# A decoder kernel on one core: first keys and values of the cross attention made inside the last self-attention round, output products in groups of two slots

## The diff under test

The key projections of batch 0 move into the last self-attention round, behind its scores; those of batch 1 and the values of batch 0 follow behind the value products of that round, and the first ten score products with their maxima stand between the query products. The float and split keys (`kf`, `kp`) leave the arena and lie over the first mixture's weights (`FW`), which are now loaded when the last keys are through. The two key stacks lie over tiles that the last round gives up earlier. VectorE makes the split of batch 0 behind the softmax, GpSimd takes the last round's query residuals as well, and the split itself is now a subtraction, a copy and a subtraction. The load of the middle weights moves behind the context load of batch 2. In the loop, keys are projected at slots 0, 4 and 8 instead of 0, 3 and 6, and the output products of two slots are issued together at odd slots, with a third buffer for the exponentials.

```diff
-K_AT, V_AT, SHIFT_AT = (0, 3, 6), (1, 4, 7), (9, 10)
+K_AT, V_AT, SHIFT_AT = (0, 4, 8), (2, 6, 7), (9, 10)
...
+        FW = sb("FW", [128, 2 * E * F0])
+        FW1 = FW[:, 0:E * F0].rearrange("p (e h) -> p e h", e=E)
+        FW2 = FW[:, E * F0:2 * E * F0].rearrange("p (a d) -> p a d", d=D)
...
         place[0] = work
-        kf, kr, kp = take(THIRDS, KC), take(KC), take(THIRDS, 3, KC, dt=bf16)
-        KS = [take(XG, SK, dt=bf16)]
-        PX = [take(XG, XQ) for _ in range(2)]
+        kf = FW[:, 0:THIRDS * KC].rearrange("p (a n) -> p a n", a=THIRDS)
+        kp = FW[:, THIRDS * KC:THIRDS * KC * 5 // 2].bitcast(bf16).rearrange("p (a c n) -> p a c n", a=THIRDS, c=3)
+        KS = []
+        for _ in (0, 1):
+            start = place[0]
...
         MX, CM, CB = take(XG, THIRDS), take(XG), take(XG, dt=bf16)
         assert place[0] <= q_work, (place[0], q_work)
+        place[0] = q_work + 2 * XG * TILE
+        PX = [take(XG, XQ)]
         place[0] = q_work
-        KS.append(take(XG, SK, dt=bf16))
+        PX += [take(XG, XQ) for _ in range(2)]
+        assert place[0] <= q_work + 2 * XG * TILE
+        place[0] = attn_end
...
-            ops.tensor_tensor(kr, kf[:, n, :], kp[:, n, 0, :], ALU.subtract).then_inc(cross_r1, 1)
-            ops.tensor_tensor(kp[:, n, 1, :], kf[:, n, :], kp[:, n, 0, :], ALU.subtract).then_inc(cross_k2, 1)
+            ops.tensor_tensor(kf[:, n, :], kf[:, n, :], kp[:, n, 0, :], ALU.subtract).then_inc(cross_r1, 1)
             engine.wait_ge(cross_r1, at)
+            apart(engine)
+            ops.tensor_copy(kp[:, n, 1, :], kf[:, n, :]).then_inc(cross_k2, 1)
             engine.wait_ge(cross_k2, at)
-            ops.tensor_tensor(kp[:, n, 2, :], kr, kp[:, n, 1, :], ALU.subtract).then_inc(cross_k3, 1)
+            ops.tensor_tensor(kp[:, n, 2, :], kf[:, n, :], kp[:, n, 1, :], ALU.subtract).then_inc(cross_k3, 1)
...
-            sp.wait_ge(attn_stack, PAIRS)
+            sp.wait_ge(attn_pv, PAIRS)
             sp.wait_ge(load_ones, 16)
             sp.dma_start(KS[0][SHIFT:SHIFT + 1], ones_scratch).then_inc(load_ones, 16)
-            for dst, src in ((MWQ, m_wq), (MWKV, m_wkv), (MWO, m_wo.rearrange("(j p) d -> p j d", p=128)),
-                             (GW, g_w), (LW, l_w), (FB2[0:E, :], f_b2), (RWQ, r_wq)):
-                sp.dma_start(dst, src).then_inc(load_middle_w, 16)
...
-            sp.wait_ge(attn_qstack, PAIRS)
+            sp.wait_ge(attn_proj, PAIRS)
...
             load_ctx(2, 0)
+            sp.wait_ge(attn_stack, PAIRS)
+            for dst, src in ((MWQ, m_wq), (MWKV, m_wkv), (MWO, m_wo.rearrange("(j p) d -> p j d", p=128)),
+                             (GW, g_w), (LW, l_w), (FB2[0:E, :], f_b2), (RWQ, r_wq)):
+                sp.dma_start(dst, src).then_inc(load_middle_w, 16)
             with sp.Fori(0, PAIRS - 2) as p:
                 cross(2 * p, 0)
                 cross(2 * p + 1, 1)
             cross(B - 4, 0)
             cross(B - 3, 1, more=False)
+            for dst, src in ((FW1, f_w1.rearrange("e p h -> p e h")),
+                             (FW2, f_w2.rearrange("e (j p) d -> p (e j) d", p=128))):
+                sp.dma_start(dst, src).then_inc(load_middle_w, 16)
...
+            def project_k(turn, u, n, at=7):
+
+                pe.wait_ge((cross_ctx0, cross_ctx1)[u], 16 * (turn + 1))
+                mm(ps[:, at, 0:KC], XWK[:, :], CX[u][:, n * KC:(n + 1) * KC]).then_inc(cross_k_proj, 1)
+
...
+            def first_scores(b, u, q, opening=False):
...
+                mm(ps[0:XQ, 5 - q % 2 if opening else 5 + q % 2, 0:KC], QS[0:STACK, b, h, :], KS[u][0:STACK, h, n * KC:(n + 1) * KC])\
+                    .then_inc(cross_smax, 1)
...
+                else:
+                    for n, at in enumerate((0, 1, 4)):
+                        project_k(0, 0, n, at)
                 for u in (0, 1):
                     pe.wait_ge(attn_probs, 2 * i + u + 1)
+                    if last:
+                        pe.wait_ge(cross_kf, 2 + u)
                     transposed(u, [P[:, u, 2 * j:2 * j + 2, :].rearrange("p a b -> p (a b)") for j in range(8)],
                                bank(u, 0, 2)).then_inc(attn_probsT, 1)
...
-                pe.wait_ge(load_rest_w, 176)
+                if last:
+                    project_k(0, 1, 0, 0)
+                    project_v(0, 0, 0, 1)
+                    project_k(0, 1, 1, 4)
+                    project_v(0, 0, 1, 5)
+                pe.wait_ge(load_rest_w, 144)
                 for u in (0, 1):
                     pe.wait_ge(attn_o, 2 * i + u + 1)
...
                     ins.then_inc(attn_proj, 1)
                 if not last:
                     values(i + 1)
+                else:
+                    pe.wait_ge(cross_kf, THIRDS + 1)
+                    project_k(0, 1, 2, 0)
+                    pe.wait_ge(cross_v, 1)
+                    project_v(0, 0, 2, 1)
+                    pe.wait_ge(attn_qstack, 2)
+                    pe.wait_ge(cross_v, 2)
+                    first_scores(0, 0, 0, True)
+                    pe.wait_ge(cross_kf, THIRDS + 2)
+                    first_scores(0, 0, 1, True)
                 pe.wait_ge(attn_normed2, i + 1)
                 for u in (0, 1):
...
                     for n in range(XG):
                         ins = mm(bank(u, 2, 2)[0:STACK, n * TILE:(n + 1) * TILE], WQS[:, n, :], XNT[:, u, :])
                     ins.then_inc(attn_stack, 1)
+                    if last:
+                        for q in (4 * u + 2, 4 * u + 3, 4 * u + 4, 4 * u + 5):
+                            first_scores(0, 0, q, True)
...
                 if kt == 0:
                     pe.wait_ge(cross_shifted, 2 * b + 2)
+                elif kt % 2 == 1 and kt > 1:
+                    pe.wait_ge(cross_probs, KT * b + kt - 1)
                 for h in range(XG):
                     ins = mm(ps[0:KN, 2 * (kt % 2) + h // 4, (h % 4) * XQ:(h % 4 + 1) * XQ],
...
-                             VX[u][0:KN, kt, h * VW:h * VW + 32], PX[kt % 2][0:KN, h, :],
+                             VX[u][0:KN, kt, h * VW:h * VW + 32], PX[kt % 3][0:KN, h, :],
...
                         if next_too if ahead == 1 else second_too:
                             first_scores(b + ahead, (u + ahead) % 2, q)
-                    if kt > 0:
-                        outputs(b, u, kt - 1)
                     if second_too and kt in K_AT:
                         n = K_AT.index(kt)
                         if n:
-                            pe.wait_ge(cross_v, THIRDS * (b + 1) + n)
+                            pe.wait_ge(cross_v, THIRDS * (b + 1) + (n if n == 1 else THIRDS))
                         project_k(turn + 1, u, n)
                     if next_too and kt in V_AT:
                         n = V_AT.index(kt)
-                        if second_too:
+                        if n == THIRDS - 1:
+                            pe.wait_ge(cross_v, THIRDS * (b + 1) + n)
+                        elif second_too:
                             pe.wait_ge(cross_kf, THIRDS * (b + 2) + n + 1)
                         elif n:
                             pe.wait_ge(cross_v, THIRDS * (b + 1) + n)
                         project_v(b + 1, 1 - u, n)
                     if next_too and kt in SHIFT_AT:
                         half = SHIFT_AT.index(kt)
-                        if half == 0:
+                        if half == 0 and second_too:
+                            pe.wait_ge(cross_kf, THIRDS * (b + 3))
+                        elif half == 0:
                             pe.wait_ge(cross_v, THIRDS * (b + 2))
                         shift_row(b + 1, half)
+                    if kt % 2 == 1:
+                        if kt > 1:
+                            outputs(b, u, kt - 2)
+                        outputs(b, u, kt - 1)
                     if not next_too:
...
                 if next_too:
                     pe.wait_ge(load_ones, 48)
+                    pe.wait_ge(attn_qstack, PAIRS)
                     scores(b + 1, 1 - u, 0)
                 outputs(b, u, KT - 1)
-            pe.wait_ge(attn_qf, PAIRS + 2)
-            for n in range(THIRDS):
-                if n:
-                    pe.wait_ge(cross_kf, n)
-                project_k(0, 0, n)
-            for n in range(THIRDS):
-                pe.wait_ge(cross_kf, THIRDS + n)
-                if n:
-                    pe.wait_ge(cross_v, n)
-                project_v(0, 0, n)
-                pe.wait_ge(cross_v, n + 1)
-                project_k(0, 1, n)
-                pe.wait_ge(attn_qstack, PAIRS)
-                for q in range(n * XG, (n + 1) * XG):
-                    first_scores(0, 0, q)
+            for q in range(10, THIRDS * XG):
+                first_scores(0, 0, q, True)
             for q in range(2 * AHEAD):
                 first_scores(1, 1, q)
-            pe.wait_ge(cross_kf, 2 * THIRDS)
             for half in (0, 1):
                 shift_row(0, half)
             pe.wait_ge(load_ones, 32)
+            pe.wait_ge(cross_kf, 2 * THIRDS)
```

(133 more changed lines are left out.)

## What the kernel has to compute

```python
x = x + _L0_attn_ref(_layernorm(x), Wq, Wk, Wv, Wo, bo)      # 16 heads of 64, safe softmax
x = x + _L0_xattn_ref(_layernorm(x), ctx_1024, ctx_1024, ...)
...
def _L0_xattn_ref(Q, K, V, W_q, b_q, W_k, b_k, W_v, b_v, W_o, b_o):   # 16 heads of 8
    q = _split_heads(Q @ W_q.T + b_q)
    k = _split_heads(K @ W_k.T + b_k)
    v = _split_heads(V @ W_v.T + b_v)
    scores = jnp.einsum('bhqd,bhkd->bhqk', q, k) / jnp.sqrt(jnp.float32(D_K))
    probs = jax.nn.softmax(scores, axis=-1)
    ctx = jnp.einsum('bhqk,bhkd->bhqd', probs, v)
    ...
    return ctx @ W_o.T + b_o
```

## The kernel as it stood

| what | value |
|---|---|
| median of three runs | 1001.82 us |
| profiled execution, its own time | 1010.52 us |
| span in the profile | 1008.7 us |
| TensorE busy | 855.8 us (85%) |
| VectorE busy | 566.3 us (56%) |
| ScalarE busy | 485.4 us (48%) |
| GpSimd busy | 285.5 us (28%) |
| chain that ended last, share of TensorE | 53% |
| chain that ended last, share of DMA | 14% |
| DMA traffic | 91.49 MB |

### One profiled run, no edit

One profiled execution on the slowest core, in us unless ns is written; L12 is line 12 of the kernel. 1 busy time (PEld: TensorE's weight loads), 2 busy tenths in 40 slices (PEclk: granted clock), 3 DMA queues, 4 the chain that ended last, 5 costly groups with the idle time before them and its releaser, 6 DMA issues.

```text
span 1008.7 us, 26147 instructions
## 1 busy us (share of the span) xinstructions
PE 855.8 (85%) x10336; PEld 649.1 (64%) x10336; DVE 566.3 (56%) x1222; ACT 485.4 (48%) x732; POOL 285.5 (28%) x228
## 2 busy tenths in 40 slices
PE   6879755859999999999999999887885487966998
PEld 4777643336666666666666677675664476864688
DVE  3446345636466666666666644665676976424535
ACT  3475545126576666666666666443431132320222
POOL 3032320314243443344344400101322554430000
PEclk9999976569799999999999999999797699875999
DMA  9000004757768888888888716100001122200000
GB/s 308 5 0 0 1 1 107 138 116 157 160 151 168 168 168 168 168 168 168 168 168 168 138 33 195 35 0 22 1 2 42 51 77 84 85 2 21 1 1 18
DMA packets 74013, 91.49 MB, mean 91 GB/s; under 512 B 5213, under 2 KB 65637, under 8 KB 73957
## 3 DMA queue, kind: packets, MB, share of 16 engines
q1 hardware_dynamic: 73958, 90.73, 39.3%
HBM read 63.41 MB, written 18.91 MB: 82 GB/s over the span
## 4 chain that ended last, share of the span: by engine, by line
PE 53%; DMA 14%; issue 10%; DVE 9%; ACT 5%; POOL 4%; SPq 3%; POOLq 0%; ACTq 0%; DVEq 0%
PE ps L235 50%; DMA k_parts<-arena 9%; DMA arena<-k_parts 4%; PE ps L454 3%; SPq L386 3%; ACT arena L966 2%; DVE arena L1680 2%; ACT QS L984 1%; POOL rstd L289 1%; DVE XN L1570 1%; DMA arena<-in_ctx_t 1%; DMA X<-in_x 1%; POOL arena L308 1%; POOL arena L304 1%; POOL arena L305 1%
## 5 line engine op out<-in xcount | busy, mean ns | idle before, releaser
L235 PE MATMUL ps<-arena 125*32 125x112 f32 (+8 forms) x5744 | 324.7, 273 | 39.7 <-POOL arena L1318 13.6
L1408 DVE TENSOR_REDUCE arena<-ps 112x1 f32<-112x500 f32 x384 | 242.7, 674 | 172.7 <-PE ps L235 172.7
L235 PEld LDWEIGHTS ps<-arena 125*32 125x32 f32 (+5 forms) x5744 | 236.9, 136 | 130.7 <-issue 111.3
L235 PE MATMUL ps<-arena,QS 56*64 56x65 f32 (+2 forms) x1344 | 183.7, 300 | 17.0 <-DMA arena<-k_parts 5.7
L1078 ACT ACTIVATE arena<-ps 125x896 f32<-125x896 f32 x192 | 176.0, 917 | 44.9 <-PE ps L235 44.1
L966 ACT ACTIVATE arena<-ps 125x512 f32<-125x512 f32 (+8 forms) x149 | 103.0, 702 | 191.9 <-PE ps L235 131.6
L235 PEld LDWEIGHTS ps<-QS,arena 97*125 97x125 bf16 x1536 | 112.5, 140 | 39.1 <-issue 35.9
L235 PEld LDWEIGHTS ps<-arena,QS 56*64 56x64 f32 (+3 forms) x1344 | 98.1, 160 | 48.5 <-issue 25.0
L235 PE MATMUL ps<-QS,arena 97*125 (+1 forms) x1536 | 126.8, 226 | 0.7 <-ACT QS L966 0.7
L304 POOL TENSOR_TENSOR arena<-arena 128x500 f32<-128x500 f32 x45 | 51.2, 1138 | 263.4 <-ACT arena L1059 263.4
L454 PE MATMUL ps<-CT,arena 128*128 128x128 f32 x312 | 47.5, 297 | 34.2 <-DVE arena L1380 8.7
(11 more groups left out here) (157 smaller groups left out, 831.4 us busy)
## 6 DMA issues: line engine op xcount, KB each, us to landing
k_parts<-arena SPq DMA_DIRECT2D x48, 375.0 KB, 6.0
arena<-k_parts SPq DMA_DIRECT2D x48, 375.0 KB, 5.1
arena<-in_ctx_t SPq DMA_DIRECT2D x16, 750.0 KB, 4.7
arena<-k_parts SPq DMA_DIRECT2D x48, 250.0 KB, 5.7
QS<-arena SPq DMA_DIRECT2D x32, 256.0 KB, 2.4
arena<-k_parts SPq DMA_DIRECT2D x48, 125.0 KB, 5.8
arena<-in_l_w SPq DMA_DIRECT2D x1, 2048.0 KB, 13.9
FW<-in_f_w SPq DMA_DIRECT2D x1, 1024.0 KB, 6.5
```

The lines of the kernel that those rows point to most:

```text
L235: return nc.tensor.matmul(o, lhsT, rhs, start=start, stop=stop, **kw)
L1408: nc.vector.tensor_reduce(MX[0:XQ, q % XG, q // XG:q // XG + 1], ps[0:XQ, 5 + q % 2, 0:KC], AX.X, ALU.max)\
```

## A guess before measuring

The prediction took the opening to be bound by six key thirds passing SyncE's store and stack transfers, then a context load, not TensorE or VectorE. It summed 1001.8 - 19 (opening) - 5 (loop) = 978 us, range 963 to 993.

## Measured

Change in run time: -2.6%.

Four runs of the changed kernel have a median of 976.31 us (973.86 to 981.18); four of the kernel before, on the same chip, 1000.26 us (997.14 to 1003.08). The ratio is 0.9739, with a 95% interval of 0.9701 to 0.9778.

A forecast was written before the change was run, and what follows sets the result against it.

The forecast's parts named there:

- Six thirds of the keys at 7.9 us each, then the context load, set the loop's entry: Before the loop: key thirds of batches 0 and 1 pass SyncE's queue one by one, 163.59 to 211.03 us, then the context.
- The chain starts at 142.4 us instead of 163.59, 21 us earlier: Last self-attention round: transfers start when the value products end; thirds end at 190, context at 197, loop starts 21 us earlier.
- the 13 to 22 that the prediction allowed the opening: Range in us for the gain before the loop, around the forecast 19.
- 2 us charged for the last round's queries slipping behind the stores: Opening: ScalarE holds batch 1's thirds for batch 0's stores, delaying queries of batches 12 to 15; 2 us off the gain.
- 19: Forecast gain in us before the loop: 21 from the earlier chain, less 2 for the delayed queries.
- A batch of 25.6 us, from 281 maxima counted in 300 us: Loop before the change: 281 maxima in 300 us, at 24 a batch, taken as 25.6 us a batch.
- 5 us from the loop, 0.35 a batch: Loop: forecast net gain of 0.35 us a batch, 5 us over 14 batches.
- half of the reason: Loop: grouping pairs halves TensorE's switches, while a batch's three thirds still cost the queue 22 to 26 us.
- the 1.5 us a batch at most: Loop: upper limit of the saving from grouping output products in pairs, at most 0.13 us a slot.
- Thirds 1 and 2, projected later, cost slack and may even turn the result: Loop: later projection leaves these key thirds less slack; if they arrive late, each of 14 batches may lose 2 us.
- the strongest way to end slower: Loop: later thirds late in every batch, 28 us lost against 19 gained, 1011 us; chance of slower 0.05.
- 978 us: Forecast time of the whole kernel: 1001.8 less 19 for the opening and 5 for the loop.

## Looking back

### Why the prediction was right

The main cause: the kernel became 24 us faster (1000.26 to 976.31 us), and about 20 us of that come from the earlier start of one chain of transfers, in which the parts of the first keys are stored to device memory and read back as stacks, six times in turn, with a context load behind them. This chain takes 54 to 55 us in each of six kernels, whatever else was changed in them. With the old loop put back under the new opening, its first store left at 142.39 us instead of 163.59, the loop's first key product came 20.6 us earlier than before (197.43 instead of 217.98), and the ratio to the kernel before was 0.980. With the start of the chain alone held back, and everything else as changed, the entry to the loop came 13.05 us later than in the changed kernel and the ratio rose from 0.974 to 0.985. The rest, about 5 us, is the loop: 24.74 us a batch instead of 25.19.

Point by point:

- *Six thirds of the keys at 7.9 us each, then the context load, set the loop's entry.* Right. From the first store at 139.56 to the context's issue at 187.04 it is 47.48 us, 7.91 a third.
- *The chain starts at 142.4 us instead of 163.59, 21 us earlier.* Right. Two kernels with this opening started it at 142.39 and 142.48, a third at 140.59. That it started at 139.56 in the changed kernel's own trace lies within what single traces differ by: the first token copy for the second normalisation, in the first round, came at 47.57 us there and at 48.49 to 49.03 in the four other kernels with the same opening (48.73 before), and in the stretch from 60 to 80 us the granted clock was 1.00 there and in the third, and 0.91 in the two that started at 142.4, under the same instructions. So of the 24.0 us between the traces of before and after, which lie above the 13 to 22 that the prediction allowed the opening, about 3 are not the change.
- *2 us charged for the last round's queries slipping behind the stores.* Mis-sized: no run shows this cost. The slip was real: ScalarE stood 3.38, 6.35 and 4.50 us behind the stores, and copied the last tokens at 161.75 us instead of 151.23. But the entry did not hang on it: TensorE was done 2.34 us before the context landed. The full 21 us of the earlier start would have been the better term than 19.
- *A batch of 25.6 us, from 281 maxima counted in 300 us.* A little long. The stretch takes in the first two batches, slowed in that trace; ten batches behind them took 25.19 us each.
- *5 us from the loop, 0.35 a batch.* The size is right: 25.19 to 24.74 us a batch, 0.45, and 5.7 us in all between the two traces. So is half of the reason. Grouping did take work off TensorE, of the 1.5 us a batch at most that was forecast 1.18 (24.82 to 23.64 us, and 24.93 with the old loop put back), but 0.73 of it came back as waits. The transfers of the key parts are the likeliest holder: when each split was made 0.85 us shorter, leaving out the second and third key parts, the median store grew from 4.9 to 5.7 us and the batch stayed at 24.77. Whether their bandwidth or the order of SyncE's queue sets the pace is open, and TensorE's own order is not excluded. The Trainium skill, page "TensorEngine Tiling (Array Packing)", section "Key Properties", says that a change of tiling mode drains TensorE. The trace agrees as far as it goes: scores use the array's full width, output products 32 columns of it, and with half as many changes between them the idle time of the output products' weight loads fell from 0.26 to 0.10 us a group.
- *Thirds 1 and 2, projected later, cost slack and may even turn the result.* Wrong, and this was the step behind the strongest way to end slower. With keys and values projected at the old slots, and the output products still grouped, a batch grew to 26.49 us and the ratio to 0.9935: most of the gain was gone. By the waits in that trace, the later slots make the grouping pay because they put projections into the slots without output products. The stores of the key parts did not suffer either: their median was 6.0 us before the change and 4.9 after it, and 5.4 with the old slots.
- *978 us.* The gain was forecast at 24 us from a base of 1001.8; it was 24.0 from one of 1000.26. That the sum agrees to a fraction of a microsecond is luck, since the runs of the changed kernel alone spread from 973.86 to 981.18.

### What to carry to other kernels

Where a stage ends on a chain of dependent transfers, as here, look for what releases the first transfer, and move the release: 20 of the 24 us came from there. When work of one kind is grouped into every other slot, move the other optional work into the slots left empty, or the engine may stand there on the next buffer. A busy time that falls by 1.2 us a batch is worth only what the next limit leaves of it, here a batch of 24.7 us that a shorter split did not move. And read a loop's pace from batches in its middle, at one clock: the mean of all 15 hid two short batches and one slow one.

### What the runs showed of the hardware

The cast of 128x500 elements from fp32 to bf16 took GpSimd 0.60 us, and a subtraction of the same size 1.13 to 1.14; on VectorE they took 0.42 and 0.67 to 0.68. A split of subtraction, copy and subtraction is thus shorter than one of three subtractions, even with one more wait in it: on GpSimd 3.21 us instead of 3.61 from its start to the store's.

In the opening a store of 375 KB took from 3.93 us, as the first transfer of the chain, to 6.38 behind the stack of the third before it. Starting each 0.85 us sooner in the loop made the median 0.8 us longer.

The granted clock differed between traces under the same instructions. TensorE stood idle for 2.3 us between 70 and 74 us in the trace of before and in that of the changed kernel; from 76 to 78 us the first then shows a granted clock of 0.50, the lower of two levels (1.2 instead of 2.4 GHz), and the second 1.00:

```profile
76.00:78.00 2.00, 2.00 (x11) 2.00 (x11) 0.29 (x1) 0.00 (x0) 0.00 (x0) 0.50 0.00 0
```

```profile
76.00:78.00 2.00, 2.00 (x13) 0.94 (x13) 1.18 (x5) 0.00 (x0) 0.00 (x0) 1.00 0.00 0
```

Two kernels with the low stretch sent their first key store 2.8 and 2.9 us later than the changed one, and about 1.4 of that had come before it (first token copy at 48.94 and 49.01 instead of 47.57). In the loop one such stretch, from 266 to 274 us at 0.50 behind a wait of 1.47 us for a stack, goes with a batch of 29.59 us instead of 25.2. Differences of that size between single traces say nothing of a change.
